# The first stage of a vision tower in a new order, with the distance's lower bound of zero on VectorE

## The edit

In the first stage the four Relu activations from PSUM to `d2`, with the squared norm as the bias, become four `tensor_scalar` operations (add, then max with 0) on VectorE. The order of the parts and some lags change on all engines: GpSimd's scaling has lag 2 in place of 3, TensorE's transposes move from lag 1 to 2, `residual` from 5 to 4, the store from 7 to 5; `correct` becomes part of `logits`. The table load of ScalarE that was written by hand ahead of Ln is taken out.

```diff
-                pipeline(sp, 0, GA, [(0, load_x), (0, load_gb), (2, clear), (7, store)], begin=2)
+                pipeline(sp, 0, GA, [(0, load_x), (0, load_gb), (2, clear), (5, store)], begin=2)
...
-                pipeline(p, 0, GA, [(0, fold), (3, scale)])
+                pipeline(p, 0, GA, [(0, fold), (2, scale)])
...
-                turn(0, 0, 0)
-                pipeline(pe, 0, GA, [(2, cross), (4, turn_probs), (0, conv_x), (0, conv_gb), (1, turn), (4, mix)], begin=2)
+                pipeline(pe, 0, GA, [(2, turn), (4, turn_probs), (2, cross), (4, mix), (0, conv_x), (0, conv_gb)], begin=2)
...
                 def distance(g, slot, rnd):
                     nj = tiles_of(g)
-                    a.wait_ge(xsq_ready, g + 1)
-                    a.wait_ge(cross_done, g + 1)
-                    after(a, lg_ready, g)
-                    for j in range(nj):
-                        last = a.activation(d2[:, j, :], psD[:, j * NN:(j + 1) * NN], ACT.Relu, bias=xsq[:, slot, j:j + 1])
-                    last.then_inc(d2_ready, 1)
                     a.wait_ge(d2_ready, g + 1)
                     a.activation(d2[:, 0:nj, :], d2[:, 0:nj, :], ACT.Sqrt).then_inc(dist_ready, 1)
...
                     a.wait_ge(dist_ready, g + 1)
                     after(a, lg_ready, g)
-                    a.nop(nofuse=True)
-                    a.preload_act_table_set("natural_log_exp_and_others")
                     a.activation(lnr[:, 0:nj, :], d2[:, 0:nj, :], ACT.Ln, bias=c["tenth"][:, :]).then_inc(ln_ready, 1)
...
-                pipeline(a, 0, GA, [(2, distance), (4, copy_eT), (2, inverse), (0, copy_h0), (1, copy_xT), (3, probs),
-                                    (0, sqrt_var)])
+                pipeline(a, 0, GA, [(2, copy_xT), (4, copy_eT), (3, probs), (1, sqrt_var), (2, distance), (2, inverse),
+                                    (0, copy_h0)])
...
-                def correct(g, slot, rnd):
+                def dist2(g, slot, rnd):
+                    v.wait_ge(xsq_ready, g + 1)
+                    v.wait_ge(cross_done, g + 1)
+                    after(v, lg_ready, g)
+                    for j in range(tiles_of(g)):
+                        last = v.tensor_scalar(d2[:, j, :], psD[:, j * NN:(j + 1) * NN], xsq[:, slot, j:j + 1], 0.0,
+                                               ALU.add, ALU.max)
+                    last.then_inc(d2_ready, 1)
+
+                def logits(g, slot, rnd):
 
                     nj = tiles_of(g)
                     v.wait_ge(r_ready, g + 1)
                     v.scalar_tensor_tensor(d2[:, 0:nj, :], d2[:, 0:nj, :], 0.1, rr[:, 0:nj, :], ALU.add, ALU.mult)\
                         .then_inc(t_ready, 1)
-
-                def logits(g, slot, rnd):
-                    nj = tiles_of(g)
                     v.wait_ge(t_ready, g + 1)
...
-                pipeline(v, 0, GA, [(3, correct), (1, stats0), (3, logits), (1, normalise0), (4, copy_eT), (5, residual),
+                pipeline(v, 0, GA, [(3, logits), (4, copy_eT), (2, dist2), (1, stats0), (1, normalise0), (4, residual),
                                     (5, stats1)])
```

## What the kernel has to compute

```python
def _L0_attn_ref(x, positions, scales, values, W_out, b_out):
    x_sq = jnp.sum(x * x, axis=-1, keepdims=True)
    p_sq = jnp.sum(positions * positions, axis=-1)
    cross = jnp.einsum('btd,nd->btn', x, positions)
    dist_sq = jnp.maximum(x_sq + p_sq[None, None, :] - 2.0 * cross, 0.0)
    dist = jnp.sqrt(dist_sq)
    attn = jax.nn.softmax(scales[None, None, :] / (dist + 0.1), axis=-1)
    out = jnp.einsum('btn,nd->btd', attn, values)
    return out @ W_out.T + b_out

h = _L0_tok_ref(x, ...)                               # 8x8 patches of a normalised image
h = h + _L0_attn_ref(_layernorm(h, axis=-1), ...)     # the first stage ends here
```

## Where the time went without the edit

| what | value |
|---|---|
| time, median of 3 runs | 3768.56 us (3767.85 to 3791.68) |
| profiled execution: its time, its span | 3762.74 us, 3760.8 us |
| VectorE (DVE) busy in each 100 us from 100 to 600 us | 94.25 to 94.52 us |
| ScalarE (ACT) busy in each 100 us from 200 to 600 us | 80.6 to 81.7 us |
| GpSimd (POOL) busy in each 100 us from 200 to 600 us | 64.8 to 68.1 us |
| TensorE (PE) busy in the same | 87.2 to 89.6 us |
| mean of one: Sqrt, Ln, Exp of `big`, 128x1024 (ACT) | 1.06, 1.15, 1.06 us |
| the four exponentials of a group, one after the other (ACT) | 2.1 us |
| Sqrt of the variance (ACT); minimum of the logits (DVE) | 0.30; 1.22 us |
| scaling of a group (POOL L557); one fold (POOL L546), four a group | 2.36; 1.77 us |
| GpSimd's wait before the scaling, for ACT's Exp (L683) | 132.1 us in 29 groups |

### Profiler output for the unedited kernel

The page is one execution under the profiler, slowest core; times in us unless marked ns, Lnnn a source line. Parts: engine busy times, 40 slices in busy tenths (PEclk is TensorE's granted clock), DMA queues, the critical chain, the costliest instruction groups (busy, mean ns, idle before and its releaser), DMA issues. The chain is left out here.

```text
span 3760.8 us, 72663 instructions
## 1 busy us (share of the span) xinstructions
PE 2673.0 (71%) x13864; PEld 1995.7 (53%) x13865; DVE 2359.8 (63%) x8618; ACT 1629.7 (43%) x4168; POOL 2732.5 (73%) x4427
## 2 busy tenths in 40 slices
PE   5988987476777677776677537777778788777760
PEld 4767765233444344443344236666667677666650
DVE  6999998466666766666676624444444444566764
ACT  5888887334343443433333214334334433333330
POOL 4666663028787878878588888888888888888881
PEclk9999998556555555555655568878887767777785
DMA  7666663313333333323233285444445444599858
GB/s 289 233 226 223 227 229 129 93 57 123 116 119 109 125 107 115 110 92 100 81 94 93 81 193 142 139 139 141 138 140 144 139 133 135 173 289 285 257 155 279
DMA packets 448702, 582.03 MB, mean 155 GB/s; under 512 B 64858, under 2 KB 388858, under 8 KB 437076
## 3 DMA queue, kind: packets, MB, share of 16 engines
q1 hardware_dynamic: 364356, 411.44, 36.5%
q0 software_dynamic: 83232, 162.29, 12.8%
q10 hardware_dynamic: 944, 6.67, 0.6%
HBM read 299.55 MB, written 306.56 MB: 161 GB/s over the span
## 5 line engine op out<-in xcount | busy, mean ns | idle before, releaser
L1023 POOL DMA_INDIRECT xed<-xr,idxs x1014 | 1007.0, 993 | 414.9 <-POOL pace L1028 178.8
L1035 POOL DMA_INDIRECT ytk<-yo,idxy x1080 | 1081.9, 1002 | 244.2 <-POOL pace L1040 208.8
L1261 PE MATMUL wide<-wdt,hT 64*128 x2160 | 377.7, 325 | 402.0 <-DVE hT L1751 401.3
L1416 ACT ACTIVATE yo<-wide,gd 128x128 f32<-128x128 f32 x1080 | 308.7, 368 | 678.8 <-PE wide L1261 634.5
L1733 DVE TENSOR_TENSOR idxy<-xin 128x1 int32<-128x1 f32 x1080 | 147.7, 163 | 692.7 <-DMA ytk<-yo,idxy 692.0
L1261 PEld LDWEIGHTS wide<-wdt,hT 64*128 64x128 f32 x2160 | 318.7, 224 | 459.8 <-issue 457.6
L1243 PE MATMUL bank<-wgu,xeT 128*128 x2160 | 397.4, 345 | 0.0
L1243 PEld LDWEIGHTS bank<-wgu,xeT 128*128 128x128 f32 x2160 | 376.6, 262 | 2.0 <-issue 0.2
L546 POOL TENSOR_TENSOR weff<-w,gam 128x640 f32<-128x640 f32 x169 | 282.3, 1699 | 44.2 <-DMA scb<-in_scales 31.4
L1177 PE MATMUL wide<-xn,e 128*128 128x128 f32 (+3 forms) x1024 | 300.7, 422 | 0.0
L557 POOL TENSOR_TENSOR big<-big,scb 128x1024 f32<-128x1024 f32 (+1 forms) x43 | 104.0, 2418 | 210.3 <-ACT big L683 210.3
(11 more groups left out here) (308 smaller groups left out, 5427.8 us busy)
## 6 DMA issues: line engine op xcount, KB each, us to landing
xin<-xed SPq DMA_DIRECT2D x1080, 113.0 KB
ytk<-zeros SPq DMA_DIRECT2D x42, 1536.0 KB, 9.6
yg<-ytk SPq DMA_DIRECT2D x42, 1536.0 KB
xs<-in_xcol SPq DMA_DIRECT2D x42, 1280.0 KB, 6.7
ytk<-yo,idxy POOLq DMA_INDIRECT x1080
xed<-xr,idxs POOLq DMA_INDIRECT x1014
H<-in_ximg SPq DMA_DIRECT2D x4, 2704.0 KB, 18.3
h1d<-H SPq DMA_DIRECT2D x42, 256.0 KB, 9.4
```

What stands on the lines that cost most here:

```text
L1023: p.indirect_dma_start(xed[:, :], bass.IndirectOffsetOnAxis(ap=idxs[:, slot, j, k:k + 1], axis=0), xr[:, slot, j, :], None, bounds_check=Z ...
L1035: p.indirect_dma_start(ytk[:, :], bass.IndirectOffsetOnAxis(ap=idxy[:, slot, j:j + 1], axis=0), yo[:, slot, j, :], None, bounds_check=128 ...
L1261: last = pe.matmul(eO[slot % 2][:, j * D:(j + 1) * D], hT[:, slot % 2, j, :], wdt[:, bass.ds(e, 1), :].rearrange("p o f -> p (o f)"), star ...
L1416: last = a.activation(yo[:, slot, j, :], eO[slot % 2][:, j * D:(j + 1) * D], ACT.Copy, scale=gd[:, slot, j:j + 1])
```

## On the chip

The kernel now needs 3.3% more time.

The changed kernel takes 3896.48 us in the median (3882.68 to 3907.44, 9 runs), against 3767.85 us of the kernel before in the same runs. The ratio is 1.0334, with a 95% interval from 1.0312 to 1.0356 (it is taken over all the executions, so it isn't exactly the quotient of the two medians): 3.3% slower, and above the range of the prediction.

What follows compares the result with a forecast made beforehand. The prediction took VectorE to set the first stage's pace, 13.8 us a group. Its terms, 1.6 - 0.7 + 0.3 = 1.2 us a group, times 43 = 50 us, led to 3820 us, range 3785 to 3885.

Steps and rivals of the forecast that it cites:

- the four operations that were to cost VectorE 1.2 us a group: First stage, VectorE: 1.6 us added, 0.7 back at the normalisation, 0.3 of waiting; 1.2 us a group, 50 us in all.
- VectorE sets the pace; it hardly ever waits.: First stage: VectorE bounds the 13.8 us a group, while ScalarE and GpSimd wait in every group.
- The Relu cost the end nothing on ScalarE.: First stage, ScalarE: taking off its four Relu (4 x 0.475 us) brings the end no gain.
- Four operations of 0.4 us on VectorE, 1.6 us a group.: First stage, VectorE: operations on 256 columns take about 0.42 us each, so four add about 1.6 us a group.
- 0.7 us a group come back at the normalisation, as the fold no longer runs beside it.: First stage, VectorE: the normalisation comes after the fold in the new order, giving about 0.7 us a group back.
- The wait for the root of the variance: First stage: VectorE waits some 0.3 us a group for ScalarE's root, now behind four exponentials and a table load.
- A loop lies close behind, 14.5 us, under the new 15.0.: First stage: a loop from logits over ScalarE to GpSimd's scaling takes 14.5 us, under the new 15.0 a group.
- With three chances in ten a third load, near 16 us a group, some 90 us in all.: First stage, ScalarE: without the handwritten load, a third of 1.28 us makes the loop the pace; three chances in ten.
- the likeliest case: First stage: no third load sets the pace, the loop stays under 15.0 us a group; 3820 us for the kernel.
- The strongest way to no loss: VectorE and GpSimd parted altogether.: First stage: the new order parts them, 2.5 us a group come back, the loop falls to 13.5; near 3756 us.

## Afterwards

### Why the prediction was wrong

The kernel became 3.3% slower, 3896 us, where 3820 us was forecast with 3885 as the upper end. The direction was right, the reason given for it was not: the four operations that were to cost VectorE 1.2 us a group gave time back in the new order.

The main cause is the order of the work on ScalarE and VectorE. A group's time is a closed loop through single buffers: logits pass, distance, Sqrt, Ln, Exp, GpSimd's scaling, correction, and the next logits pass. The old order kept the exponentials and the root of the variance off that loop, beside the scaling; the new one puts minimum, exponentials, a table load and the root of the variance between the logits pass and the Sqrt. With the new order and lags alone (Relu on ScalarE, table load by hand kept) a group took 16.92 us against 13.81 before, and the kernel 3904.71 us, as much as with the whole change. By its timeline 4.8 us came onto the loop ahead of the Relu, and 1.6 us left it elsewhere. That these parts are what the order costs is read from timelines; no run took them off the loop again by themselves, as the one that tried (exponentials behind Ln and Exp, VectorE's copy later) ran into a second loop over TensorE and took 18.75 us a group. The second cause is the third table load: with the load ahead of Ln put back by hand into the kernel after, 16.53 came down to 15.42 us a group and the time to 3857.51 us; with it taken out of the kernel before, 13.81 went up to 15.09 us and the time to 3830.30 us.

Step by step:

- "VectorE sets the pace; it hardly ever waits." This is the step that failed. VectorE was busy 94% of the stage, but part of that was waiting: a copy of eight columns whose work is 0.17 us was booked with 0.96, as it stood behind GpSimd's scaling. With one table load more on ScalarE and VectorE's work as before, the old order became 1.28 us slower a group and the same copy 1.28 us longer, while VectorE's busy time stayed (379 us of 400 against 378). An engine that sets the pace by its own work doesn't react like that.
- "The Relu cost the end nothing on ScalarE." Wrong for the same reason: they stood on the loop, between logits and Sqrt. ScalarE's wait ahead of them was a link of the loop and no slack.
- "Four operations of 0.4 us on VectorE, 1.6 us a group." The size was right (4 x 0.475 by the profile, 1.65 us from first to last), the place was not. In the new order they run beside the exponentials, and the move gave 1.5 us a group back (16.92 to 15.42). In the old order the move alone cost 1.2 us, and the kernel took 3810 us.
- "0.7 us a group come back at the normalisation, as the fold no longer runs beside it." It happened (0.51 to 0.34 us each) and brought nothing, as VectorE waits afterwards. (The prediction set 4 x 0.51 against 1.12, which would be 0.9; the 0.51 overlap, and from first to last the four took 1.81 us.) The wait for the root of the variance came as said, 0.36 us.
- "A loop lies close behind, 14.5 us, under the new 15.0." The loop was the pace, and its size is the second step that failed. With two loads it measured 15.42 us. It was too short in the forecast by the correction pass: I let it run beside the scaling, and the two exclude each other. Without that pass the kernel after had a pace 0.97 us shorter. (The durations named for the loop add up to 14.0 us and not to 14.5; the half microsecond above them has no source and hid part of the error. With the correction's 1.2 us they give 15.2.)
- "With three chances in ten a third load, near 16 us a group, some 90 us in all." The third load came, and the pace was 16.53. The mechanism was right and the size low, because it rested on the 14.5; and the likeliest case went without it. On the third load the Trainium skill (ScalarE: Activation LUTs, "Table sets: the hidden batching unit") says that Ln followed by Exp takes one load. Here that held only with the load written by hand; without it the trace has a load ahead of each (three a group). The Trainium skill (ScalarE: Activation LUTs, "What ACT_TABLE_LOAD costs") gives about 1283 ns for a load and about 1380 ns more for a drain; the trace agrees with the first (1283) and not with the second, since a load more cost 1.28 us in the old order.
- "The strongest way to no loss: VectorE and GpSimd parted altogether." They were parted at the normalisation and at the copy. The logits pass still ran beside a fold (2.14 us in the mean, 1.2 alone), and the correction now met the scaling.

### What to carry to other kernels

A busy share near one says that an engine sets the pace only if its instructions take their bare time: compare each with the same instruction elsewhere in the trace, and take one that is far too long for its size as a wait. In a pipeline with single buffers write the loop down from one pass of a buffer to its next, over all engines, and sum that; work that is moved or put in another order costs what it adds to that loop, whichever engine does it. Parts of another group (here the exponentials and the root of the variance) belong where their engine would wait for that loop anyway, as in the kernel before, not between two of its links. Moving them can bring a second loop to the front, so sum that one too.

### What the runs showed of the hardware

- VectorE's passes from SBUF to SBUF with two tensors, and its fp32 copy and `tensor_scalar` from SBUF to SBUF, exclude GpSimd's `tensor_tensor`. In the kernel before without its table load by hand an eight-column copy took 2.09 to 2.38 us beside a scaling of 2.36 us, and 0.17 us in the kernel after. A scaling of 2.36 us took 3.3 us where VectorE's correction (1.2 us) had started 0.13 us earlier. A fold took 1.25 us alone and 2.2 us or more where a pass of VectorE (1.2 us) came ahead of it, and the logits pass 1.2 us alone and 2.2 us behind a fold. The mean time of the normalisation was 0.51 us an operation beside the folds and 0.34 without. Each waits until the other's instruction is done. The minimum of the logits (1.22 us) and the operations that read PSUM (0.34 and 0.475 us) had the same times with and without GpSimd beside them. The Trainium skill (SBUF — State Buffer, "Who interferes with whom") has the rule: the port pair that VectorE and GpSimd share is an exclusive lock, and the engine that comes second blocks until the whole instruction of the other is done. The traces agree, by the numbers above.
- Who stands waiting when the other's instruction ends gets in first: in the kernel before VectorE's correction starts at 583.20, at the scaling's end, and all four folds behind it; with the Relu moved to VectorE ahead of the minimum, VectorE came 0.3 us late in every other group, the first fold had the turn, and the correction took 1.97 us in place of 1.21.
